# SyncE issues the first group's head loads ahead of values and second packs; the attention block ends without GpSimd's drain

## The edit

SyncE waits for the first two packs of the second half, issues the twelve head loads, then the values, then the second packs (g = 1); before, ScalarE issued the head loads as its last work of the projections, and SyncE sent the second pack's upper half, the values and the lower half. The warm-up products between the turned x and the first unit go from 12 to 4. The block of projections and attention ends without GpSimd's drain, and SyncE waits there for GpSimd's last averages and sums.

```diff
             for i in HALVES:
                 for g in range(KD):
+                    last = (i, g) == (FIRST_LATER - 1, KD - 1)
+                    if last:
+                        for out in (q_out[0], k_out[0]):
+                            sp.wait_ge(out, OUTS + FIRST_LATER * OUTS)
+                        for heads, landed in zip(FIRST_HEADS, proj["heads_in"]):
+                            load_heads_of(sp, group, packs, heads, landed)
+                        sp.wait_ge(v_read, (i + 1) * U + 2)
+                        send_values(sp, v_dram, vals, i, v_out)
                     sp.wait_ge(pool_lo, 6 + (i + 1) * 6 - (3 if g == 0 else 0))
                     send_pack(sp, packs, pack[g], i, g, slice(K_HI, 8), k_out[g])
-                    last = (i, g) == (FIRST_LATER - 1, KD - 1)
-                    if last:
-                        sp.wait_ge(v_read, (i + 1) * U + 2)
-                        send_values(sp, v_dram, vals, i, v_out)
                     sp.wait_ge(lo_done, 2 + (i + 1) * 2 - (1 if g == 0 else 0))
                     send_pack(sp, packs, pack[g], i, g, slice(0, K_HI), q_out[g])
...
-            def first_heads():
-                for out in (q_out[0], k_out[0]):
-                    act.wait_ge(out, OUTS + FIRST_LATER * OUTS)
-                for heads, landed in zip(FIRST_HEADS, proj["heads_in"]):
-                    load_heads_of(act, group, packs, heads, landed)
-
...
             roots(BT, NT, 3)
-            first_heads()
...
             kit.clear_again(sp)
+            sp.wait_ge(averaged, ALL_HALVES)
+            sp.wait_ge(bo_added, NT // BO_TILES)
             all_stored(GROUPS)
...
                     elif kind(event) == "x" and kind(after) != "x":
-                        run(12)
+                        run(4)
...
-                with nc.Block() as block:
+                with nc.Block(no_gpsimd_drain=True) as block:
```

## The computation

```python
x = L0_attn_x
x = x + 0.5 * _L0_ffn_ref(_layernorm(x, axis=-1), L0_ffn_Wg, L0_ffn_W_in, L0_ffn_W_out)
x = x + _L0_attn_ref(_layernorm(x, axis=-1), L0_attn_Wq, L0_attn_bq, L0_attn_Wk, L0_attn_bk, L0_attn_Wv, L0_attn_bv, L0_attn_Wo, L0_attn_bo, L0_attn_J_attn, L0_attn_lambda_attn)
x = x + 0.5 * _L0_ffn_ref(_layernorm(x, axis=-1), L0_ffn_Wg, L0_ffn_W_in, L0_ffn_W_out)
return x
...
# _L0_attn_ref, 16 heads of 16
scores = jnp.einsum('bhid,bhjd->bhij', Q, K) / scale
QJ = jnp.einsum('bhid,hde->bhie', jnp.tanh(Q), J_attn)
delta = jnp.einsum('bhie,bhje->bhij', QJ, jnp.tanh(K))
scores = scores + lambda_attn * delta
causal = jnp.triu(jnp.ones((S, S), dtype=bool), k=1)
scores = jnp.where(causal, -jnp.inf, scores)
probs = jax.nn.softmax(scores, axis=-1)
out = jnp.einsum('bhij,bhjd->bhid', probs, V)
out = out.transpose(0, 2, 1, 3).reshape(B, S, D)
return jnp.einsum('bsd,ed->bse', out, Wo) + bo
```

## Where the time went without the edit

| what | value |
|---|---|
| time, median of 3 runs | 1585.13 us (1582.15 to 1585.33) |
| the profiled execution | 1582.78 us, span 1580.9 us |
| PE busy | 1450.2 us (92%) |
| DVE busy | 1024.7 us (65%) |
| ACT busy | 711.6 us (45%) |
| POOL busy | 682.4 us (43%) |

### Profiler output for the unedited kernel

The page is one execution under the profiler, slowest core; times in us unless marked ns, Lnnn a source line. Parts: engine busy times, 40 slices in busy tenths (PEclk is TensorE's granted clock), DMA queues, the critical chain, the costliest instruction groups (busy, mean ns, idle before and its releaser), DMA issues. The chain is left out here.

```text
span 1580.9 us, 26022 instructions
## 1 busy us (share of the span) xinstructions
PE 1450.2 (92%) x9128; PEld 1106.2 (70%) x9128; DVE 1024.7 (65%) x2609; ACT 711.6 (45%) x1117; POOL 682.4 (43%) x650
## 2 busy tenths in 40 slices
PE   4699999999876999999999999999975999999998
PEld 3589988989765755555555555555554888989997
DVE  7855665555384777777767777887357666565554
ACT  5333333333231155666666656666554333333332
POOL 1375556564522533333333331323403556656643
PEclk9799999999988999999999999999997999999999
DMA  9454443442469926666666568572055444345422
GB/s 308 130 108 97 95 92 62 88 100 28 71 211 246 270 75 169 168 169 168 169 168 169 154 169 232 165 218 104 29 178 161 110 95 81 73 96 100 92 39 25
DMA packets 125721, 208.63 MB, mean 132 GB/s; under 512 B 24424, under 2 KB 86376, under 8 KB 122536
## 3 DMA queue, kind: packets, MB, share of 16 engines
q1 hardware_dynamic: 88216, 156.91, 34.7%
q0 software_dynamic: 30720, 38.46, 14.9%
q10 hardware_dynamic: 6672, 11.81, 2.6%
HBM read 126.36 MB, written 84.64 MB: 133 GB/s over the span
## 5 line engine op out<-in xcount | busy, mean ns | idle before, releaser
L2064 ACT ACTIVATE a_wts<-a_s_psum 128x1024 f32<-128x1024 f32 (+1 forms) x384 | 300.7, 809 | 183.2 <-PE a_s_psum L2196 181.2
L1939 DVE CUSTOM_DVE_ANT_0 a_m_psum<-a_m_psum,mask 128x128 f32<-128x128 f32 (+3 forms) x512 | 248.9, 502 | 128.1 <-PE a_m_psum L2160 119.7
L2160 PE MATMUL a_m_psum<-a_kp,a_qp 96*128 96x512 f32 (+2 forms) x768 | 284.7, 397 | 30.2 <-DVE a_parts L1939 14.7
L2160 PEld LDWEIGHTS a_m_psum<-a_kp,a_qp 96*128 96x128 f32 x768 | 144.1, 189 | 141.7 <-DVE a_parts L1939 63.4
L1888 POOL TENSOR_SCALAR_AFFINE_SELECT a_wts<-a_wts 128x512 f32<-128x512 f32 x128 | 78.2, 634 | 333.2 <-ACT a_wts L2064 333.2
L1032 ACT ACTIVATE e_act_a<-e_a_psum 128x512 f32<-128x512 f32 (+1 forms) x192 | 101.2, 527 | 259.7 <-PE e_a_psum L1109 259.7
L2196 PE MATMUL a_s_psum<-a_qp,a_kp 97*128 97x512 f32 (+2 forms) x768 | 210.1, 355 | 0.4 <-ACT a_wts L2064 0.2
L243 POOL DMA_INDIRECT e_slots<-normalized,e_token x160 | 167.0, 1044 | 81.7 <-issue 47.5
L949 DVE TENSOR_TENSOR e_hid<-e_act_a,e_g_psum 128x512 f32<-128x512 f32 (+1 forms) x192 | 114.6, 597 | 131.8 <-PE e_g_psum L1109 127.6
L1942 DVE TENSOR_REDUCE a_parts<-a_m_psum 128x1 f32<-128x512 f32 x256 | 176.3, 689 | 12.7 <-PE a_m_psum L2160 10.4
L1128 PE MATMUL e_o_psum<-e_w_hi,e_h_hi 128*128 128x256 f32 x640 | 183.2, 286 | 0.0
(11 more groups left out here) (275 smaller groups left out, 2758.4 us busy)
## 6 DMA issues: line engine op xcount, KB each, us to landing
packs<-x_res SPq DMA_DIRECT2D x48, 512.0 KB, 5.9
e_w_raw<-in_W_in SPq DMA_DIRECT2D x16, 1024.0 KB, 6.5
a_qp<-packs SPq DMA_DIRECT2D x15, 1024.0 KB, 8.0
a_kp<-packs SPq DMA_DIRECT2D x15, 1024.0 KB, 13.9
e_w_raw<-in_W_out SPq DMA_DIRECT2D x16, 512.0 KB, 8.7
normalized<-r_xn SPq DMA_DIRECT2D x16, 512.0 KB, 4.5
packs<-q_pack SPq DMA_DIRECT2D x16, 512.0 KB, 6.9
attended<-a_o_sb ACTq DMA_DIRECT2D x32, 256.0 KB, 4.8
```

What stands on the lines that cost most here:

```text
L1939: nc.vector.tensor_tensor_reduce(products, products, c["mask"][:, QC - width:], 1.0, MASKED, ALU.add, ALU.max, top).then_inc(max_read, 1)
L2064: nc.scalar.activation(wts[(u * NS + s) % 2][:, j, 0:w], s_ps[q % 2][:, 0:w], ACT.Exp).then_inc(weighed, 1)
L2160: nc.tensor.matmul(m_ps[bank((n, h, z))][:, 0:stream], qp[n % NB][0:PACK, h, qt * P:(qt + 1) * P], kp[n % NB][0:PACK, h, part * QC:part * ...
```

## Timing with the edit

The edit hardly moved the run time (-0.32%).

The changed kernel takes 1579.38 us (median of 8 runs, 1575.19 to 1582.62) against 1585.23 us of the kernel before in the same comparison (8 runs): ratio 0.9968, 95% interval 0.9956 to 0.998. That is 5.9 us by the medians, where 8.3 us were forecast. The two spans therefore differ by 1.3 us only: the third block, which the change does not touch, took 426.4 us in one trace and 430.1 us in the other. So the traces are compared here inside the second block (projections and attention). On the page of before, TensorE's tenths at the seam are 7 and 6 (the two slices from 435 to 514 us); the 7 and 5 stand in the slices from 1146 us on, which lie mostly in the third block.

What follows compares the result with a forecast made beforehand. The prediction took ScalarE's queue, not TensorE's work, to bound the seam between projections and attention. 7 us there plus 1.3 us at the block's end made 8.3 us off 1585.1 us: about 1577 us, range 1572.5 to 1581.5 us.

Steps and rivals of the forecast that it cites:

- 7 us net at the seam of projections and attention: Between the first batch's projections and attention: front gain of 7 to 8.5 us, mostly absorbed by slack, taken as 7 us.
- 1.3 us at the block's end: From the last store's landing to the next block, 2.85 us before: 1.3 us off, directly on the path.
- What bounds it is ScalarE's queue: At the seam, ScalarE's twelve head loads delay its rounding of x; with SyncE issuing, it can start about 9 us earlier.
- The first head at 490 to 491 us: At TensorE's first score product: the first head, landing at 494.38 us, becomes the next limit; ahead of values and second packs, 490 to 491.
- The shift of 7 to 8.5 us: At the seam's front: gain left once the first head limits, less if the first product waits longer.
- that slack: At the seam's last tangent product: GpSimd resumed on the first later half's pack at 529.86 us, some 9 us ahead.
- its case for a slower kernel: First groups: packs and values some 10 us later, next loads slip, 12 us stall, about 1589 us; chance of slower 0.04.
- The shorter warm-up: Before the first score product: eight warm-up products fewer only keep TensorE from being late for the first head.

## Looking back

### Why the forecast had the direction and overstated the size

The forecast was about 1577 us, 8.3 us off, from 7 us net at the seam of projections and attention and 1.3 us at the block's end. Measured were 1579.38 us against 1585.23 us (ratio 0.9968, interval 0.9956 to 0.998). Times "after the block's start" count from the first instruction of the block of projections and attention; the others from the start of the trace. The "first reduction" is VectorE's first maximum of score products of the first group; the "last tangent product" is TensorE's, on what GpSimd prepares from the tangents of the third half.

**The main cause.** The gain has two sources that do not depend on each other. The end without GpSimd's drain is worth about 2.2 us by itself (1582.62 us against 1584.84 us with only the end changed; from the last store's issue to the next block 2.55 us instead of 4.85 us). The first group's heads ahead of values and second packs bring the first reduction 6.9 us earlier, from 73.83 us to 66.92 us after the block's start, and what follows up to the first tangent product 7.4 us earlier, but 4.6 us are lost 42 us after the first reduction, where TensorE waits for GpSimd before the last tangent product, and another 0.7 us until attention's first exponential, which starts 123.43 us after the block's start instead of 125.49 us. So 2.1 us of the forecast 7 us are left there in the trace; against the trace of the kernel with only the end changed, whose seam is that of before, they are 3.8 us. With the head loads and the shorter warm-up alone changed, the end as before, the kernel took 1580.46 us against 1584.84 us, 4.4 us by the medians.

**"What bounds it is ScalarE's queue": right, but moving the loads off it is not enough.** ScalarE's rounding of the turned x, which VectorE needs before its first reduction, did end last, and with the loads on SyncE it starts at 490.08 us instead of 498.62 us, as forecast. Two runs separate the issuing engine from the order. With the loads on SyncE but behind the second packs, ScalarE rounded at 489.74 us, SyncE issued the last of the first head's loads by 497.25 us only, and TensorE waited 10.0 us for that head: nothing was gained at the seam. With the loads on ScalarE, and values and second packs held back until the last was issued, the first reduction came 4.6 us earlier than before. That too goes through ScalarE's queue: its twelve issues took 6.8 us instead of 12.6 us, so that the rounding began at 494.32 us, while the first product moved by 0.8 us only (66.95 against 67.77 us after the block's start). So the new order is worth 4.6 us by shortening ScalarE's issues, and taking these off ScalarE adds 2.3 us.

The Trainium skill, page "DMA: Bandwidth & Descriptors", section "Issuing engines are not separate DMA queues", says that issuing from several engines at once saves only the time of issuing, which it calls usually small beside the transfer. The 2.3 us agree with the first part: they are time of issuing. As for the second part, it was the sum that counted here: before, single issues took 0.4 to 2.1 us, beside 5.1 to 6.6 us (medians) from issue to landing of most of these loads, but the twelve together held ScalarE for 12.6 us.

**The first head at 490 to 491 us: late by 2.3 to 3.3 us.** The forecast put its landing at 494.38 us down to the values and second packs ahead of it. With these behind it, it was there at 493.33 us: the last of its four loads was issued by 488.93 us (489.52 us before), and it landed 4.4 us later (4.9 us before). The shift of 7 to 8.5 us that was estimated for the front still became 6.9 us, since ScalarE's rounding, and not the head, had set the first reduction before.

**"The pack lands no earlier, most of the shift fits into that slack, 7 us net": the step that failed.** Two things were wrong in it. The slack was counted from GpSimd's start on the second pack of the third half (103.25 us after the block's start) to the last tangent product (112.02 us), 8.8 us; but GpSimd itself needs 2.54 us from there until that product can start (533.69 to 536.23 us), so 6.2 us were free. And the first pack, which GpSimd has to see sent, did not land at the same time but later: GpSimd resumed 3.45 us later, at 106.70 us. By the first tangent product the stage was 7.42 us ahead (83.66 against 91.08 us after the block's start). 7.42 + 3.45 - 6.2 = about 4.65 us, and TensorE's wait there is 4.58 us. The forecast named the way to this as its case for a slower kernel (the next groups' loads and GpSimd's packs slip), but put nothing for it into the sum.

**Why the pack is late, shown.** After the change SyncE issues the second group's loads at 508.85 to 512.2 us (497.75 to 501.3 us before), since it first waits until all packs and values of the first batch have landed, and these now follow the heads. The last two issues of the third half's first pack then take 8.35 us, from 515.51 us on, behind those loads, and its four transfers take 15.8 us (median) from issue to landing, against 8.8 us before. With the second group's load moved behind these packs they took 5.7 us, GpSimd resumed 97.68 us after the block's start and waited for ScalarE instead of a transfer, TensorE's wait was gone, and the kernel took 1573.08 us (ratio 0.9918, interval 0.9906 to 0.993). A rival, that the transfers are saturated and any order only moves the wait, falls: TensorE then waited 0.2 us for transfers at the seam. How much of the gain beyond the wait is due to the order of the next half's tokens, which the same edit moved ahead too, is not shown.

The same page of the Trainium skill, section "Queues, rings and completion order", says that SyncE and ScalarE have a ring each on the same DMA engines, and that each ring's descriptors are consumed in order. The traces agree: on SyncE's ring the pack's transfers took 15.8 us behind the second group's loads and 5.7 us ahead of them.

**Why it is later than before and not as late, argued.** While SyncE holds its queue, the DMA engines run partly dry twice. The table by windows has us, busy us and counts of each engine, and last the granted clock, the DMA share and GB/s; after:

```profile
484.00:488.00 4.00, 1.86 (x10) 1.86 (x10) 3.16 (x9) 0.00 (x0) 0.23 (x2) 0.78 0.42 121
...
508.00:512.00 4.00, 3.40 (x19) 2.49 (x17) 2.85 (x11) 0.34 (x1) 0.21 (x1) 1.00 0.68 182
```

and before:

```profile
484.00:488.00 4.00, 2.65 (x12) 2.60 (x12) 3.26 (x9) 0.00 (x0) 0.23 (x2) 0.67 1.00 300
...
508.00:512.00 4.00, 3.14 (x20) 2.57 (x19) 2.09 (x6) 1.55 (x3) 3.65 (x5) 1.00 1.09 219
```

A share of 0.42 and of 0.68 in 4 us each leaves 2.3 + 1.3 = 3.6 us unused, about the 3.45 us by which the pack came later (2.4 us against the trace with only the end changed, so the two agree within the scatter between executions). No run took these two gaps away by themselves.

**The end: 1.3 us forecast, 2.3 us measured.** The mechanism was right and the size too small. The end without the drain is worth 2.2 us by the medians of the run that changed it alone. From the last store's landing to the next block there were 2.85 us and now there are 0.56 us (2.56 less the store's 2.0 us). The forecast took the 1.56 us that GpSimd idled at the end of the first mixture as what a block without the drain must leave; that number was no bound for this end.

**The shorter warm-up: no part of the gain, as forecast.** With twelve warm-up products put back the first reduction came 66.59 us after the block's start (66.92 us with four) and the ratio was 0.997 (0.995 to 0.999).

### What to carry to other kernels

Slack behind an engine's wait is counted to the moment at which the consumer's input is ready, not to the moment at which the waiting engine resumes, and both the shift and what the change does to the awaited transfer are set against it. When a load is moved ahead in a queue, follow what is issued after it up to the next stage: a wait in the queue's owner ("all has landed") turns one load's new place into a later start of everything behind it. Here most of the early gain was kept by sending what another engine waits for ahead of a load that is needed only later: 5.3 us at the first reduction, 4.8 us at attention's first exponential. And an engine that issues loads beside its own work is held for as long as the issues take, which the order of another engine's transfers can change.

### What was not expected of the hardware

Twelve loads cost ScalarE 12.6 us of issuing before (485.79 to 498.41 us), with single issues of 2 us, while packs and values were being sent from SyncE's queue; with these held back, the same twelve issues on ScalarE took 6.8 us (487.24 to 494.05 us), none over 0.61 us. So the time of an issue here depended on what else was in flight.

TensorE's granted clock fell at the new wait. In the changed kernel, where it stood 4.58 us before the last tangent product, the profile's windows show 0.76 for 532 to 536 us, 0.50 for 536 to 540 us and 0.89 for 540 to 544 us, that is 1.2 GHz for a stretch after the idle time, and the product took 0.76 us instead of 0.50 us; with the second group's load behind the packs, and so without the wait, all windows from 524 to 540 us show 1.00. From this product to attention's first exponential it took 14.19 us in the changed kernel and 13.46 us there.
